# The local layers' two large weight transfers, asked for by ScalarE instead of SyncE

**Trace summary.** One profiled execution on the slowest core, in us unless ns is written; L12 is line 12 of the kernel. 1 busy time (PEld: TensorE's weight loads), 2 busy tenths in 40 slices (PEclk: granted clock), 3 DMA queues, 4 the chain that ended last, 5 costly groups with the idle time before them and its releaser, 6 DMA issues. The chain is left out here.

```text
span 2571.8 us, 52147 instructions; the slowest of 8 cores (2546.9 to 2571.8 us)
## 1 busy us (share of the span) xinstructions
PE 2122.1 (83%) x17798; PEld 1350.1 (52%) x17798; DVE 1896.8 (74%) x3434; ACT 1787.8 (70%) x3808; POOL 1338.4 (52%) x949
## 2 busy tenths in 40 slices
PE   4889989889998986777777777797899989989856
PEld 1444444444444442444444444375777777777633
DVE  4777777777787773699999999613777777777542
ACT  4888888888898872567666676533787767777613
POOL 5645544445444410588888888410644545444320
PEclk8999999999999997899999999888999999999967
DMA  7999999999999990201011010030323233232200
GB/s 202 317 314 290 297 294 294 291 299 301 292 296 298 295 304 5 50 2 25 20 18 26 10 18 2 22 116 19 99 56 95 57 92 94 55 95 58 58 1 5
DMA packets 205602, 352.43 MB, mean 137 GB/s; under 512 B 27766, under 2 KB 55292, under 8 KB 203580
## 3 DMA queue, kind: packets, MB, share of 16 engines
q1 hardware_dynamic: 204620, 348.44, 46.1%
q10 hardware_dynamic: 720, 0.66, 0.1%
HBM read 161.84 MB, written 142.87 MB: 118 GB/s over the span
## 5 line engine op out<-in xcount | busy, mean ns | idle before, releaser
L667 POOL TENSOR_TENSOR l1a_prob<-l1a_ex,l1a_rec 128x1024 f32<-128x1024 f32 x256 | 514.9, 2012 | 86.5 <-ACT l1a_rec L624 86.5
L1158 DVE CUSTOM_DVE_ANT_0 l0a_ex<-l0a_ring_psum,l0a_rel 128x512 f32<-128x512 f32 x512 | 350.6, 686 | 199.0 <-PE l0a_ring_psum L974 155.8
L1118 ACT ACTIVATE l0a_pc<-l0a_pps_psum 128x640 f32<-128x640 f32 x512 | 354.7, 694 | 90.1 <-PE l0a_pps_psum L963 87.2
L1111 ACT ACTIVATE l0a_ex<-l0a_ex,l0a_ntop 128x512 f32<-128x512 f32 x512 | 366.7, 717 | 42.7 <-DVE l0a_ntop L1158 33.2
L616 ACT ACTIVATE l1a_ex<-l1a_s_psum 128x1024 f32<-128x1024 f32 x256 | 262.2, 1025 | 178.5 <-PE l1a_s_psum L531 178.1
L1165 DVE COPY l0a_et<-l0a_ring_psum 128x512 f32<-128x512 f32 x512 | 352.0, 688 | 5.1 <-PE l0a_ring_psum L981 2.4
L981 PE MATMUL l0a_ring_psum<-model_ident,l0a_ex 128*128 128x128 f32 x2048 | 313.4, 276 | 36.8 <-DVE l0a_ntop L1158 32.9
L884 POOL TENSOR_SCALAR l0a_own_k<-l0a_kk,l0a_marks 128x512 f16<-128x512 f16 x128 | 199.5, 1564 | 244.5 <-PE l0a_ring_psum L974 244.4
L581 DVE TENSOR_REDUCE l1a_top<-l1a_s_psum 128x128 bf16<-128x1024 f32 x256 | 310.9, 1215 | 8.2 <-PE l1a_s_psum L524 8.2
L588 DVE TENSOR_REDUCE l1a_total<-l1a_ex 128x128 f32<-128x1024 f32 x256 | 309.5, 1209 | 1.9 <-ACT l1a_ex L616 1.9
L981 PEld LDWEIGHTS l0a_ring_psum<-model_ident,l0a_ex 128*128 128x128 f32 x2048 | 235.5, 141 | 103.4 <-DVE l0a_ntop L1158 50.7
(11 more groups left out here) (369 smaller groups left out, 4337.9 us busy)
## 6 DMA issues: line engine op xcount, KB each, us to landing
scratch<-l0a_pc SPq DMA_DIRECT2D x512, 272.0 KB, 5.7
l0a_rel<-scratch SPq DMA_DIRECT2D x128, 1024.0 KB, 9.0
l2fw_swapped<-l2fw_raw SPq DMA_DIRECT2D x384, 64.0 KB, 2.0
l2f_vev<-model_xt SPq DMA_DIRECT2D x96, 64.0 KB, 1.9
l2f_wqkv<-in_L_ffn_Wqkv SPq DMA_DIRECT2D x3, 1536.0 KB, 7.8
l2fw_wqkv<-in_L_ffn_Wqkv SPq DMA_DIRECT2D x3, 1536.0 KB, 7.9
l1fw_w<-in_L_ffn_w SPq DMA_DIRECT2D x16, 256.0 KB, 5.4
l2f_vev<-model_xt SPq DMA_DIRECT2D x144, 16.0 KB, 1.8
```

The source lines that it names most:

```text
L667: nc.gpsimd.tensor_tensor(prob[n % PROBS][:].rearrange("p b q -> p q b"), ex[n % EXS][:], rec[n % EXS][:].rearrange("p (q b) -> p q b", b= ...
L1111: nc.scalar.activation(ex[g % EXS][t][:], ex[g % EXS][t][:], ACT.Exp, scale=-1.0, bias=ntop[:, g % 2, t:t + 1]).then_inc(ex_ready, 1)
L1118: nc.scalar.activation(pc[g % KEPT][:, t, :], p_ps[t % 2][:, first_col:first_col + WIN], ACT.Copy).then_inc(pc_ready, 1)
L1158: nc.vector.tensor_tensor_reduce(ex[g % EXS][t][:], ring[content_place(TB * g + t) % RING][:], rel[g % RINGS][:, t, :], 1.0, 3.0e38, ALU.a ...
```

**Old kernel.**

| | before |
|---|---|
| median of 3 runs (lowest to highest) | 2652.17 us (2567.61 to 2707.7) |
| the profiled execution, its own time | 2573.8 us |
| its span, slowest core | 2571.8 us |
| spans of the 8 cores | 2546.9 to 2571.8 us |
| mean granted TensorE clock, by core | 0.950 to 0.957 |
| the six local layers in the span | about 1789 to 2420 us |

**Reference program.**

```python
DIM = 128; DEPTH = 6; HEADS = 16; DIM_HEAD = 64; WINDOW = 32     # INNER = 1024, x is 512 x 128 per core
def attn_layer(x, Wqkv, qs, ksc, Wo):
    q, k, v = split(x @ Wqkv)                 # Wqkv: 128 x 3072, Wo: 1024 x 128
    q = l2norm(q) * qs;  k = l2norm(k) * ksc
    q = q * cos * scale + rotate_half(q) * sin * scale
    k = k * cos * inv   + rotate_half(k) * sin * inv
    return local_attention(q, k, v) @ Wo
def ffn_layer(x, g, bln, W1, b1, W2, b2):
    a, gate = split(layernorm(x, g, bln) @ W1 + b1)
    return a * gelu(gate) @ W2 + b2
for i in range(DEPTH):
    x = attn_layer(shift_tokens(x), Wqkv[i], q_scale[i], k_scale[i], Wo[i]) + x
    x = ffn_layer(shift_tokens(x), ln_g[i], ln_b[i], W1[i], b1[i], W2[i], b2[i]) + x
```

**Modification.** From pass 6 on SyncE asks only for the smaller weights (`W1`, `b1`, `lnb`, the three pieces of `W2`), and so begins with them two passes earlier in the layer. ScalarE asks for `Wqkv` at the end of pass 7 of each of the first five layers and for `Wo` at the end of pass 8, behind the activations of that pass.

```diff
@@ sync
                         if r == 6 and layer >= 1:
                             sp.wait_ge(result_made, 2 * FT * layer)
                             sp.wait_ge(x_ready, 2 * layer)
-                        loads = attention_loads(a, g, layer + 1) + gated_loads(a, g, layer + 1)
+                        loads = gated_loads(a, g, layer + 1)
                         if r - 6 < len(loads):
                             dst, src, loaded = loads[r - 6]
                             sp.dma_start(dst, src).then_inc(loaded, 16)
@@ scalar
+                def next_weights(layer, part):
+                    if layer >= 2 and part == 0:
+                        act.wait_ge(result_made, 2 * FT * (layer - 1))
+                    dst, src, loaded = attention_loads(a, g, layer)[part]
+                    act.dma_start(dst, src).then_inc(loaded, 16)
+
                 for i in steps:
 ...
                         root(h)
                     elif k == 1:
                         gelus(h)
+                    layer, r = divmod(i, 2 * FT)
+                    if r in (7, 8) and 0 <= layer < DEPTH - 1:
+                        next_weights(layer + 1, r - 7)
```

**After the run.** New time over old: 0.992, so faster.

| | before | after |
|---|---|---|
| median of 6 runs each (lowest to highest) | 2574.2 us (2565.6 to 2707.7) | 2552.64 us (2544.1 to 2675.14) |
| ratio, 95% interval | | 0.992 (0.9891 to 0.9949) |
| the profiled execution, its span | 2573.8 us, 2571.8 us | 2548.67 us, 2546.7 us |
| mean span of the 8 cores | 2559.8 us | 2537.0 us |
| granted TensorE clock, by core | 0.950 to 0.957 | 0.953 to 0.961 |

The change is a small gain, 0.8%, within the 2% that counts as the same. Some executions of either kernel come out a few per cent longer with a lower clock on one die; the ratio leaves them out, and two of the three times known when the prediction was made (2652.17 and 2707.7 us) were such. With three more the median of before is 2574.2 us.

The account below looks back on a forecast made before the run. The prediction took VectorE, ScalarE and TensorE as all nearly full in the local stage, the change touching one wait per layer. 14 us won less 6 us of costs gave 2652 - 8 = 2644 us, range 2555 to 2690 us.

Parts of the forecast that it names:

- one wait per layer: Local stage: VectorE's wait for the swaps behind Wqkv, 5.26 us in the layer shown, about 26 us over five loads.
- The wait behind `Wqkv`: VectorE's wait for swaps, local stage: to shrink from 5.3 to about 2.5 us, 5 x 2.8 = 14 us won.
- ScalarE's price and `Wo`'s pass: Local stage: ten ScalarE requests at about 0.6 us, and Wo holding its own swaps a little; 6 us lost for both.
- net 8 us: Local stage: 14 us won at the wait less 6 us of costs, 8 us or 0.3% faster.
- The strongest way to the other side: Local stage: swaps land no earlier, Wo's pass stalls by 4 us, requests cost 6 us; 26 us more, 2678 us.
- The level and the range: Whole kernel: 2652 us before, 2644 us forecast after, range 2555 to 2690 us to hold the earlier times' spread.
- Within 2%: Whole kernel: hardly any change, chance 0.90; faster or slower by over 2% got 0.05 each.

**Why the prediction was wrong.**

The change made the kernel 0.8% faster (ratio 0.992, 0.9891 to 0.9949), 19.1 us in the six local layers as the mean of the 8 cores. The main cause is that VectorE and TensorE stop for less time at two places of each layer of 16 passes, and that TensorE's clock therefore stays up: in these layers it ran 36.8 us per core at its low level (1.2 GHz) before and 13.2 us after, by an estimate 11.8 of the 19.1 us. By place, 12.6 us come from the last passes of the layers, 13 to 15, where the small weights no longer stand in the way, and 7.4 us from passes 6 to 10, around the two large loads; the others are 0.9 us longer. By part, with ScalarE's requests alone the layers were 11.3 us faster (ratio 0.9956); with the small weights early alone they were 3.5 us faster and the kernel was not measurably faster (0.9997, 0.9972 to 1.0022), because `W1` then stands behind `Wqkv` and ahead of the same swaps, which cost 9.1 us there. "Swaps" are the 64 KB transfers that hand VectorE its rotated q and k.

- **Where the time goes.** The prediction took one wait per layer, that of VectorE for the swaps behind `Wqkv`, as all that the change touches. That step failed. The diff also lets SyncE begin with the small weights two passes sooner, and the prediction gave that no term. With that part alone the last passes of the layers took 94.8 us instead of 106.9 us. Two things held them: TensorE's bias products waited for the last piece of `W2` (without that wait alone these passes fell by 8.4 us; the wait itself is about 0.5 us per layer, the rest was clock), and the small requests stood ahead of the swaps (in the changed kernel, one 64 KB piece put back cost 4.9 us).
- **The price of standing still.** The prediction counted waits at their length and gave TensorE's clock no term. On one core, in one pass, VectorE waited 1.76 us for a swap before and 1.31 us after; the pass behind took 7.33 us at a granted clock of 0.67 before and 5.04 us at 1.00 after, its four transposes of 128x128 1.06 us and 0.60 us. That the clock is a cause and not a symptom is shown by the kernel before with extra transposes that only fill TensorE's idle time: every transfer as before, VectorE waiting as long for its swaps (45.9 us against 45.4 us), 4.7 us at the low level, and the layers 12.3 us faster (the kernel by 0.3%, ratio 0.9966, 0.9938 to 0.9993). With half of the low level's time counted as lost, the estimate for the whole change is (36.8 - 13.2) / 2 = 11.8 us, and for the filled kernel 16 us. The first fits within the 19.1 us measured; the second is 3.7 us more than the 12.3 us, and whether the extra transposes cost that much is not shown. The Trainium skill, TensorE: Matmul & The Clock Gate, Terms, puts the penalty of low-clock time at that time x (1 - K/N), K/N being the share of the clock that is passed on, so a half here; the traces agree in size, as just said.
- **The wait behind `Wqkv`.** It was to shrink from 5.3 to 2.5 us per layer, 14 us in all. At the start of pass 8, where it stood, it shrank about as forecast, from 24.6 to 12.7 us in five layers. What failed is the pass behind, for which the prediction had `Wo` hold its swaps "a little", within a cost of 6 us: VectorE, which had not waited at the start of pass 9, now waited 9.7 us there. So the waits of passes 6 to 10 went only from 30.5 to 27.2 us, 3.3 us in all. On the slowest core the load lands no sooner (8.1 to 9.0 us, 7.9 us before), and swaps asked for next to it are late whichever queue holds it. The Trainium skill, DMA: Bandwidth & Descriptors, Issuing engines are not separate DMA queues, says that requests of different engines "will ultimately run on the same 16 DMA engines and interleave with each other". The traces agree: the other queue took only those 3.3 us off the waits.
- **ScalarE's price and `Wo`'s pass.** 6 us were set against the gain for both. For ScalarE no cost shows: its request takes 0.36 us beside running activations, and its waits for the product fell from 49.9 us to 38.3 us on the slowest core of each. `Wo` is asked for beside the swaps for which VectorE waits those 9.7 us at the start of pass 9; `Wqkv` is still under way there too, and what share is `Wo`'s is not measured. The net 8 us forecast for this place is near the 7.4 us that passes 6 to 10 became shorter, but by luck: by the estimate above, 4.1 of the 7.4 us are clock (low-clock time from 18.9 to 10.7 us), which had no term, and 3.3 us are waits.
- **The strongest way to the other side**, swaps that land no earlier, 4 us more in the pass behind and 26 us lost, came in part: the pass behind did stall, by 1.9 us per layer, but the first stall was halved, ScalarE's requests cost nothing to be seen, and the kernel was not slower.
- **The level and the range.** 2644 us was set from 2652.17 us, the median of three times that lay high; with six it is 2574.2 us. Of the 91 us between 2644 and the 2552.64 us measured, 78 us are this level. The range ended at 2555 us, 12.6 us below the lowest time known, and a gain of 21.6 us between the medians, where 8 us were forecast, went past it. "Within 2%", held for the likeliest, is what came.

What stays open: what decides whether the swaps of pass 8 or those of pass 9 are the late ones. The early small weights do not help the early passes as well: with them early or late, beside ScalarE's requests, passes 6 to 10 took 192.3 us. The 8.4 and 4.9 us of the two late causes were measured in different kernels, and need not add up to the 12.6 us.

**What to carry to other kernels.**

Read all that a moved request drags along: the others in its queue move too, and here they shortened the end of each layer by more than the moved loads shortened their own place. In this kernel a large load beside latency-bound swaps disturbed them from either queue; what paid was to put small loads in passes with room, and to let a consumer wait only for the piece that it uses. Where TensorE stands for one or two microseconds at a time, look at the granted clock of the stretch behind, and count, as an estimate, up to half of its low time as lost; filling such a gap with useless matmuls is a cheap test of how much that is.

**What the runs showed of the hardware that was not expected.**

- A stand of 1.58 us of TensorE, after a pass in which it was busy 6.28 of 6.64 us, was followed by a pass at a granted clock of 0.67. A stand of 1.13 us, after a pass busy 6.46 of 6.69 us, was followed by one at 1.00. But in the kernel with a piece put back a wait of VectorE of 1.80 us (core 6, 1984.59 us) was followed by a pass at 1.00 and 5.03 us.
- A stand of 0.23 us and one of 0.48 us within a microsecond were followed by a pass at 0.77 (7.40 us), where without the second it ran at 1.00 (5.03 us); on the same core, the pass that begins at 2096.57 us, behind a stand of 1.08 us and with the same 0.48 us, ran at 1.00 (5.75 us). No single stand's length tells beforehand whether the clock falls.
- 1.5 MB asked for by ScalarE took 0.36 us of its queue and no visible time of its activations.
- Four swaps of 64 KB, with 341 KB asked for ahead of them and a 1.5 MB load asked for on the other queue 2.2 us after the first, were all there only 9.0 us after they were begun (1940.82 to 1949.84 us); the median swap lands in 2.0 us.
